# Queries of a chunk made one chunk earlier, row maxima spread over pairs two to seven, output bias moved into the projection

## What was changed

- The queries of chunk c + 2 are made within chunk c (those of chunk 1 still in pairs 0 and 1 of chunk 0): statistics after pair 3, normalization after pair 4, transposes in pair 5, projection in pair 6. They are written to device memory at once and read back after the last scores of chunk c. Chunk 2 makes no queries.
- The 32 row tiles for the next chunk's maxima are spread over pairs 1 to 6 in chunks 1 and 2, counted from zero (6, 5, 5, 6, 6, 4); in chunk 0 they stay at eight in each of pairs 3 to 6. The two first tiles of a pair stand ahead of its scores, except in the first pair that has tiles.
- VectorE forms the halves of the maxima in pair 6 rather than in pair 7.
- The output bias is no longer added to x on GpSimd (16 instructions of 128 x 256); it is split into three bf16 rows and added in the output projection by one bf16 matmul of 256 columns for each of the 16 tiles.
- TensorE's fillers (`keep_clock`, matmuls whose result nobody reads): six in pair 0 of chunks 1 and 2 go, eight in chunk 1 ahead of the positions of chunk 0 go, and eight are added in chunk 0 ahead of the first row tile.
- In pair 7 of chunks 1 and 2, the positions of the experts are computed after the value products of pair 6 rather than ahead of them. GpSimd's order in a chunk changes with it.

```diff
 PRE = 3
 
 
+ROW_TILES = ((0, 0, 0, 8, 8, 8, 8, 0), (0, 6, 5, 5, 6, 6, 4, 0))
+
+
+AHEAD = ({"spread": 3, "norm": 4, "xt": 5, "q": 6}, {"spread": 3, "norm": 4, "xt": 5, "q": 6})
+
+
+def fetch(step, c, j):
+
+    return c + 2 < NCH and AHEAD[min(c, 1)][step] == j
+
+
+def row_tiles(c, j):
+
+    t = ROW_TILES[min(c, 1)] if c + 1 < NCH else (0,) * PAIRS
+    return range(sum(t[0:j]), sum(t[0:j + 1]))
+
...
@@ misc_uses
     out = []
-    if c + 1 < NCH:
-        out += {0: [("xt", c + 1, 0), ("xt", c + 1, 1)], 1: [("q", c + 1, 0), ("q", c + 1, 1)],
-                7: [("m", c + 1)]}.get(j, [])
+    if c == 0:
+        out += {0: [("xt", 1, 0), ("xt", 1, 1)], 1: [("q", 1, 0), ("q", 1, 1)]}.get(j, [])
+    if fetch("xt", c, j):
+        out += [("xt", c + 2, 0), ("xt", c + 2, 1)]
+    if c + 1 < NCH and j == 7:
+        out += [("m", c + 1)]
+    if fetch("q", c, j):
+        out += [("q", c + 2, 0), ("q", c + 2, 1)]
     if c == 0 and j == 2:
...
-            def q_bounce(c):
+            def write_queries(c):
                 sp.wait_ge(s_ql, 2 * (c + 1))
-                for h in range(2 if c else 0):
+                for h in range(2):
                     sp.dma_start(qd[h][:, c * QC:(c + 1) * QC].rearrange("(k p) n -> p k n", p=P),
                                  qhl[:, h]).then_inc(s_qout, 16)
+
+            def read_queries(c):
                 sp.wait_ge(s_qout, 32 * (c + 1))
                 if c >= 2:
...
             for c in range(NCH):
-                if c + 1 < NCH:
-                    q_bounce(c + 1)
+                if c == 0:
+                    write_queries(1)
+                    read_queries(1)
                 if c >= 1:
                     x2_out(c - 1)
+                if c + 2 < NCH:
+                    write_queries(c + 2)
                 if c + 1 < NCH:
                     m_spread(c + 1)
+                if c + 2 < NCH:
+                    read_queries(c + 2)
             x2_out(NCH - 1)
 
 
...
+            steps = [0]
+
+            def then(ins):
+
+                steps[0] += 1
+                ins.then_inc(s_pool, 1)
+                pool.wait_ge(s_pool, steps[0])
+
+            def split_bias():
+
+                pool.wait_ge(s_side, 16 * 2)
+                for g in range(3):
+                    then(pool.tensor_copy(bpart[:], boB[:]))
+                    row = slice(32 * g, 32 * g + 1)
+                    then(pool.tensor_copy(bo3[row], bpart[row]))
+                    if g < 2:
+                        then(pool.tensor_tensor(boB[:], boB[:], bpart[:], ALU.subtract))
+                pool.memset(bpart[0:1].bitcast(U32), 0).then_inc(s_bo, 1)
 
...
-            add_bias(0)
-            add_bias(1)
+            split_bias()
             for c in range(NCH):
                 if c >= 1:
                     rsqrt(c - 1, ve2, rstd2, s_ve2, s_rstd2)
+                if c + 2 < NCH:
+                    rsqrt(c + 2, ve, rstd, s_ve, s_rstd)
...
                 if 1 <= c < NCH - 1:
                     bases(c - 1)
                     gates(c - 1)
-                    dispatch(c - 1, range(1))
-                if c + 2 < NCH:
-                    rsqrt(c + 2, ve, rstd, s_ve, s_rstd)
-                if 1 <= c < NCH - 1:
-                    dispatch(c - 1, range(1, QT))
+                    dispatch(c - 1, range(QT))
                     ids(c + 1)
-                if c + 2 < NCH:
-                    add_bias(c + 2)
...
-                    if c + 1 < NCH:
-                        if j == 0:
-                            turn("xt", xt, s_xt, c + 1, [(s_ql, 2 * (c + 1))])
-                        if j == 1:
-                            q_high(c + 1)
-                    if c >= 1 and not (c == NCH - 1 and j == 7):
+                    if c == 0 and j == 0:
+                        turn("xt", xt, s_xt, 1, [(s_ql, 2)])
+                    if c == 0 and j == 1:
+                        q_high(1)
+                    if fetch("xt", c, j):
+                        turn("xt", xt, s_xt, c + 2, [(s_ql, 2 * (c + 2))])
+                    if c >= 1 and j < 7:
                         post(c - 1, j)
                     if j == 7 and c + 1 < NCH:
                         m_rows(c + 1)
                     if j >= 1:
                         pv_out(c, j - 1)
+                    if fetch("q", c, j):
+                        q_high(c + 2)
+                    if 1 <= c < NCH - 1 and j == 7:
+                        post(c - 1, j)
...
-            def norm(c, src, st, mvt, vet, rs, out, s_v_, s_r, s_out, between=None):
+            def spread_of(src, st, mvt, vet, done):
 
                 for i in range(QT):
                     mark(dve.bn_stats(st[:, i, :], src(i)))
@@ -752,19 +787,27 @@
                 for i in range(QT):
                     mark(dve.bn_aggr(mvt[:, i, :], st[:, i, :]))
                 settle()
-                dve.tensor_scalar(vet[:].unsqueeze(2), mvt[:, :, 1:2], EPS, None, ALU.add).then_inc(s_v_, 1)
-                if between is not None:
-                    between()
-                dve.wait_ge(s_r, c + 1)
+                dve.tensor_scalar(vet[:].unsqueeze(2), mvt[:, :, 1:2], EPS, None, ALU.add).then_inc(done, 1)
+
+            def scaled(c, src, mvt, rs, out, ready, done):
+
+                dve.wait_ge(ready, c + 1)
                 for i in range(QT):
                     dve.tensor_scalar(out(i), src(i), mvt[:, i, 0:1], rs[:, i:i + 1], ALU.subtract,
-                                      ALU.mult).then_inc(s_out, 1)
-
-            def norm_x(c):
+                                      ALU.mult).then_inc(done, 1)
+
+            def x_spread(c):
+
                 dve.wait_ge(s_x[c], 16)
                 if c >= 1:
+                    dve.wait_ge(s_xn, QT * c)
+                spread_of(lambda i: x[:, c * QT + i, :], st6, mv, ve, s_ve)
+
+            def x_normed(c):
+
+                if c >= 1:
                     dve.wait_ge(full[turns[("xt", c - 1, 1)][0]], turns[("xt", c - 1, 1)][1] + 1)
...
 
-            def maxes(c, js):
-                for j in js:
-                    for i in range(QT):
-                        n = ((c - 1) * PAIRS + j) * QT + i
-                        dve.wait_ge(mx_full[n % 2], n // 2 + 1)
-                        dve.tensor_reduce(nm[:, i, 2 * j:2 * j + 2],
-                                          ps[:, MX[n % 2], 0:2 * KEYS].rearrange("p (h k) -> p h k", h=2),
-                                          AX.X, ALU.max, negate=True).then_inc(mx_free[n % 2], 1)
+            def maxes(c, tiles):
+                for g in tiles:
+                    j, i = divmod(g, QT)
+                    n = (c - 1) * PAIRS * QT + g
+                    dve.wait_ge(mx_full[n % 2], n // 2 + 1)
+                    dve.tensor_reduce(nm[:, i, 2 * j:2 * j + 2],
+                                      ps[:, MX[n % 2], 0:2 * KEYS].rearrange("p (h k) -> p h k", h=2),
+                                      AX.X, ALU.max, negate=True).then_inc(mx_free[n % 2], 1)
...
                     if g == 0:
-                        dve.wait_ge(s_xb, QT * (c + 1))
                         if c >= 1:
...
             for c in range(NCH):
                 for j in range(PAIRS):
-                    if c + 1 < NCH:
-                        if j == 1:
-                            q_low(c + 1)
-                        if 3 <= j <= 6:
-                            maxes(c + 1, (2 * j - 6, 2 * j - 5))
-                    if j == 7 and c + 1 < NCH:
+                    if c == 0 and j == 1:
+                        q_low(1)
+                    maxes(c + 1, row_tiles(c, j))
+                    if j == 6 and c + 1 < NCH:
                         m_halves(c + 1)
                     if c == 0 and j == 2:
                         own_values(1)
                     late = j in (2, 6, 7)
                     if late:
                         lows(c, j)
+                    if fetch("q", c, j):
+                        q_low(c + 2)
                     if c >= 1:
                         post(c - 1, j)
                     if not late:
                         lows(c, j)
-                if c + 2 < NCH:
-                    norm_x(c + 2)
+                    if fetch("spread", c, j):
+                        x_spread(c + 2)
+                    if fetch("norm", c, j):
+                        x_normed(c + 2)
             for j in range(PAIRS):
                 post(NCH - 1, j)
                 if j == 0:
@@ -1078,10 +1121,10 @@
...
-            def product(out, lhs, rhs):
+            def product(out, lhs, rhs, first_=True):
 
                 for k in range(KD):
-                    mm = pe.matmul(out, lhs(k), rhs(k), start=(k == 0), stop=(k == KD - 1))
+                    mm = pe.matmul(out, lhs(k), rhs(k), start=(first_ and k == 0), stop=(k == KD - 1))
                 return mm
 
...
-            def score_rows(c, js, tiles=range(QT)):
-
-                for j in js:
-                    for i in tiles:
-                        n = ((c - 1) * PAIRS + j) * QT + i
```

(109 more changed lines are left out.)

## The computation

```python
def block(x, ctx, mask, g_xattn, g_ffn, ...):
    q, k, v = layernorm(x) @ Wq.T + bq, ctx @ Wk.T + bk, ctx @ Wv.T + bv   # split into 16 heads
    scores = q @ k.T / sqrt(16)
    scores = where(mask == 0, -1e9, scores)
    x = x + tanh(g_xattn) * (softmax(scores) @ v @ Wo.T + bo)
    xf = layernorm(x)
    topv, topi = top_k(softmax(xf @ Wg), 2)          # gates: topv over its sum
    # each expert takes at most 538 tokens, in order of the tokens
    y = gelu(expert_in @ W1 + b1) @ W2 + b2
    return x + tanh(g_ffn) * (rows of y gathered per token, times the gates)
```

## The kernel as it stood

| | before |
|---|---|
| median of 3 runs | 522.87 us (519.06 to 522.98) |
| the profiled execution | 520.16 us |
| its span | 518.3 us |
| busy: TensorE (PE) / VectorE (DVE) | 424.7 / 327.8 us |
| busy: ScalarE (ACT) / GpSimd (POOL) | 157.5 / 164.3 us |
| mean granted clock of TensorE | 0.927 |

### One profiled run, no edit

The page is one execution under the profiler, slowest core; times in us unless marked ns, Lnnn a source line. Parts: engine busy times, 40 slices in busy tenths (PEclk is TensorE's granted clock), DMA queues, the critical chain, the costliest instruction groups (busy, mean ns, idle before and its releaser), DMA issues. The chain is left out here.

```text
span 518.3 us, 8948 instructions
## 1 busy us (share of the span) xinstructions
PE 424.7 (82%) x3475; PEld 323.1 (62%) x3484; DVE 327.8 (63%) x762; ACT 157.5 (30%) x343; POOL 164.3 (32%) x150
## 2 busy tenths in 40 slices
PE   2797798779869796887704799999999999999890
PEld 2343455456546463665502698888889898989790
DVE  2667788977877767767470484757576656667320
ACT  2203434433334232563000523233232414141400
POOL 5204300410076002700472025161607070527042
PEclk9989979998999887998856999999999999999995
DMA  8492516061724100210223207163636454433021
GB/s 239 103 226 99 146 43 250 19 187 50 286 61 143 41 1 19 84 42 1 72 85 94 86 9 202 41 175 75 167 84 133 117 125 123 93 113 36 9 27 17
DMA packets 45616, 50.85 MB, mean 98 GB/s; under 512 B 10532, under 2 KB 42026, under 8 KB 45348
## 3 DMA queue, kind: packets, MB, share of 16 engines
q1 hardware_dynamic: 25784, 28.76, 18.4%
q0 software_dynamic: 14480, 15.30, 13.8%
q10 hardware_dynamic: 5316, 6.30, 3.7%
HBM read 36.20 MB, written 18.20 MB: 105 GB/s over the span
## 5 line engine op out<-in xcount | busy, mean ns | idle before, releaser
L1354 PE MATMUL ps<-w,p 128*108 128x256 bf16 (+1 forms) x320 | 88.9, 278 | 0.0
L703 ACT ACTIVATE x<-ps,b1c 128x270 f32<-128x270 f32 x112 | 48.1, 482 | 128.8 <-PE ps L1332 128.8
L1352 PE MATMUL ps<-w,x 128*108 128x256 bf16 (+1 forms) x280 | 78.0, 278 | 2.2 <-DVE p L745 2.0
L1353 PE MATMUL ps<-qs,x 128*108 128x256 bf16 (+1 forms) x280 | 76.5, 273 | 0.0
L745 DVE TENSOR_TENSOR p<-x 128x538 bf16<-128x538 f32 x56 | 40.3, 720 | 47.1 <-ACT x L703 47.0
L1332 PE MATMUL ps<-ks,w 128*128 128x270 bf16 x256 | 66.7, 280 | 2.7 <-DVE ks L745 1.9
L1333 PE MATMUL ps<-ks,w 128*128 128x268 bf16 x256 | 65.8, 281 | 0.0
L548 POOL DMA_INDIRECT out_y<-ou,idt x20 | 40.6, 2029 | 79.1 <-DVE ou L1039 60.3
L548 POOL DMA_INDIRECT out_y<-xs,idt x20 | 40.5, 2023 | 72.2 <-DVE xs L1039 65.5
L745 DVE TENSOR_TENSOR pl<-p 103x1536 bf16<-103x1536 f32 x32 | 56.4, 1767 | 9.2 <-ACT p L603 9.2
L789 DVE TENSOR_REDUCE nm<-ps 128x2 f32<-128x308 f32 x96 | 42.8, 475 | 15.3 <-PE ps L1101 11.3
(11 more groups left out here) (141 smaller groups left out, 770.5 us busy)
## 6 DMA issues: line engine op xcount, KB each, us to landing
w<-in_W SPq DMA_DIRECT2D x12, 1024.0 KB, 7.0
expert_rows<-in_empty POOLq DMA_DIRECT2D x8, 546.4 KB, 5.2
w<-in_W ACTq DMA_DIRECT2D x4, 1024.0 KB, 7.9
xgbuf<-expert_rows SPq DMA_DIRECT2D x7, 438.8 KB
x<-in_x SPq DMA_DIRECT2D x4, 512.0 KB, 5.7
qs<-q_high SPq DMA_DIRECT2D x8, 256.0 KB, 3.8
out_y<-x SPq DMA_DIRECT2D x4, 512.0 KB, 3.4
qs<-q_low SPq DMA_DIRECT2D x4, 256.0 KB, 4.4
```

The lines of the kernel that those rows point to most:

```text
L703: act.activation(hrow(m)[:, w], ps[:, H_BANK[b], 0:(CA if ch == 0 else CB)], ACT.Gelu_apprx_tanh, bias=b1c[:, par, m:m + 1]).then_inc(h_fr ...
L1352: pe.matmul(o, hh, wh, start=(m == 0), stop=False)
L1353: pe.matmul(o, hh, wl, start=False, stop=False)
L1354: mm = pe.matmul(o, hlo, wh, start=False, stop=(m == HM - 1))
```

## Expected

VectorE and TensorE together were taken to bound the attention chunks, neither full because both idle in turn. Terms -8 - 5 + 1 + 3 + 1 = -8 us, about -10 with less waiting at the maxima: 513 us, range 506 to 520.

## Timing with the edit

Run time went down by 0.67%.

The changed kernel took 520.1 us (median of 20 runs, 513.99 to 527.09), the kernel before 521.73 us (20 runs, 519.06 to 523.27). The ratio is 0.9933, 95% interval 0.991 to 0.9956: 3.5 us of 522 gained, where about 10 were forecast. The ratio compares undisturbed executions alone, 12 of the changed kernel's 20 (their median is 518.3 us), since the other eight were over 1.5% slower than its fastest. From lowest to highest the changed kernel's times are three times as wide apart as before.

A forecast was written before the change was run, and what follows sets the result against it.

The forecast's parts named there:

- the returns: Costs set against the gains: chunk 0 plus 3 us, late read-back 1 us, bias matmuls about 1 us.
- Chunk 2, a gain of 8 us (11 before a discount): Chunk 2: without query work and with even maxima, 45 us, a gain of 11; 8 counted, since cross-engine chains remain.
- the halves of the maxima: Chunk boundaries: maxima turned a pair earlier mean less waiting, up to 3 us over two boundaries.
- Chunk 1, a gain of 5 us from the spread: Chunk 1: same work, but spread row tiles take 4 to 6 of VectorE's 11 idle us; 5 counted.
- Chunk 0, a cost of 3 us: Chunk 0: takes on chunk 2's query work while VectorE idles 10 of 47.5 us; plus 3 us.
- The late read-back, 1 us: Chunk 1, pair 1: may wait 1 to 2 us for chunk 2's queries, read back late; 1 counted.
- The strongest way to the other side: Late read-back delays first row tiles, chunk 0's packed pairs cost 6 us, gates' chain moves behind: 525 us.
- The bias matmuls, 1 us: TensorE: the added bias matmuls cost about 1 us.

## Looking back

### Why the prediction was wrong

The forecast was 513 us, in a range of 506 to 520. Measured were 520.1 us, and against the kernel before a gain of 3.5 us instead of about 10. The direction was right, and the largest gain came where it was forecast; the gain counted on for the spread did not come, and the returns were priced too low.

**The main cause.** What chunk 2 gained (14.2 us) was handed back in chunk 0 (9.2) and chunk 3 (4.2), and chunk 1, where 5 us were counted on the spread of the row tiles, gained nothing. The work on the queries costs its full price in its new place, pairs 5 and 6, which are full: cutting that work down in chunk 0 alone shortened the chunk by 4.8 us (53.2 to 48.4 us, granted clock 0.97 and 1.00), and cutting it down in chunk 1 alone shortened that one by 5.1 us (55.2 to 50.1 us, 0.90 and 0.91). In chunk 0 this is new work. In chunk 1 it was there before, in pairs 0 and 1, and was not free there either: these two pairs took 12.6 us with it in the kernel before and 5.7 without it when the row tiles were bunched again. With the move and without the spread chunk 1 took 53.6 us, against 56.1 before and 56.7 with both: what failed there was the spread.

**Chunk 2, a gain of 8 us (11 before a discount).** Up to 3 more were counted at the halves of the maxima. It gained 14.2 us: more than forecast. It loses the queries, and TensorE's wait for the halves (8.6 us over three boundaries) is gone everywhere. A part may be a shift into chunk 3, whose scores now start ahead of the router's last steps; chunks 2 and 3 together gained 10.0 us. The mechanism held, and the discount was too large.

**Chunk 1, a gain of 5 us from the spread.** This is the step that failed most. The chunk took 56.7 us against 56.1. I had taken 4 to 6 of VectorE's 11 idle microseconds as room that row tiles in pairs 1 and 2 would fill. Most of the idle time is not there. Chunk 1 of the kernel before, pairs 0 to 2 and then pairs 3 to 6 (the third and first figures of busy time are VectorE's and TensorE's):

```profile
92.71:110.84 18.13, 15.86 (x112) 10.47 (x112) 14.71 (x22) 9.05 (x17) 5.70 (x5) 1.00 0.31 77
110.84:139.38 28.54, 25.28 (x209) 15.82 (x208) 22.13 (x49) 8.97 (x19) 3.73 (x6) 0.88 0.53 181
```

VectorE is idle for 3.4 us in pairs 0 to 2 and for 6.4 in pairs 3 to 6, where it has its row tiles and waits 3.8 us for TensorE to make them; and TensorE, which must make the tiles too, has 2.3 us free in pairs 0 to 2. With the tiles bunched again, and nothing else altered, chunk 1 took 53.6 us, 3.1 less than with the spread, and chunk 2 2.9 more; with none in pair 3 chunk 1 took 56.0, and the 3.8 us that TensorE stands at its third tile of pair 3 moved to pair 4 and became 5.6. The row tiles have two banks, and both engines go in program order: where VectorE is in the residual and the second normalization, TensorE stands at its third tile, and VectorE waits for tiles later (7.0 us in chunk 1, 3.8 before). In these orders idle time was passed between the engines and not filled. Holding the clock in pair 3 gave 0.9 us. The whole kernel still lost 6.4 us with the tiles bunched again (526.4 against 520.0), but in chunk 3, which has none, and not where the spread was to help.

**Chunk 0, a cost of 3 us.** It cost 9.2 us. Up to 4.8 are the work of chunk 2's queries; I had laid it against 10 idle microseconds of VectorE, though TensorE's projection of 3.7 us stands between row tiles there. Most of the rest goes with the clock of its first pairs: granted 0.80 from 45 to 62 us in this trace, 1.00 before. Without an edit in chunk 0 it took 56.3 to 57.0 us in four executions with 0.80 or 0.90 in that stretch, and 53.2 in one with 1.00; with eight fillers there it took 53.5 to 54.5 in three, all at 1.00. This part comes and goes between executions.

**The late read-back, 1 us.** In chunk 1 TensorE waited 1.3 us for it, 0.8 before, so the count was near. But with a shorter chunk 0 the wait was 3.9 us at once.

**Chunk 3, not in the sum.** It got 4.2 us longer without any new work on VectorE (29.80 us both times). GpSimd scatters the rows of chunk 1 from 0.9 us after chunk 3's first exponential on, and not from 1.8 us ahead of it, since the router's steps follow later; behind them it stood 2.34 us at the token numbers before it took the root that the second normalization needs. With the root put ahead of that copy (and eight fillers in chunk 0) chunk 3 took 41.6 us, about its old length. The strongest way to the other side that the prediction named spoke of this chain, and the sum left it out.

**The bias matmuls, 1 us.** Not measured alone. From the start of chunk 0's output projection to the start of the next work the traces show 3.90 us with them (115.32 to 119.22) and 3.45 us before (106.02 to 109.47): 0.45 us in a chunk, 1.8 in all, where TensorE is not always the engine waited for.

What stays open: why the bunched order ran chunk 3 at a granted clock of 0.83 and 5.7 us longer, and how the price of the query work divides between the engines, and between the projection's length and its place in the order. Query work kept in pairs 0 and 1 beside spread tiles was not tried, since the row tiles of pair 1 need the queries.

### What to carry to other kernels

Price a piece of work by the stretch that it moves into, engine by engine, and set against it what the old stretch gives back: query work with 4.7 us on TensorE cost about 5 us in two chunks in which VectorE, the engine taken for the bound, had 10 us idle. Look in which pairs the idle time lies before it is counted as room: only 3.4 of 10.8 us lay where the tiles went. Between two engines that are tied by two buffers and program order, ask what each waits for, and whether a new order removes that wait or hands it on. When a stage gets shorter, look at which chain on a third engine did not get shorter with it: here GpSimd's scatter. With one reordered step on GpSimd that stage took 3.7 us less, more than the whole measured gain.

### What the runs showed of the hardware

- The same instructions in the same place ran at different clocks from one execution to the next. In six executions of kernels that share the changed kernel's start, TensorE stood 2.4 us ahead of its transposes in pair 0 of chunk 0; the granted clock from 45 to 62 us was 0.80 in one, 0.90 in three and 1.00 in two. With eight fillers in that stand 0.7 us of wait were left and the clock was 1.00, in three executions of three. In the stretch at 0.80 a 512-column matmul took 0.63 us instead of 0.38.
- VectorE's normalization of four 128 x 256 tiles took 1.40 us in the kernel before, and 1.81 us at the same place in the changed one, where GpSimd's first casts and copies of the bias run beside it (47.97 to 48.89 us, inside its 47.23 to 49.04). The Trainium skill, page "GPSIMD Engine Reference", section "Specifications", says that GpSimd's interfaces to the on-chip memory are shared with VectorE, with contention for some forms of VectorE's instructions. The 0.41 us agree with it; the overlap is seen here and was not tested.
- The expert part, whose code did not change, took 229.2 to 231.5 us in nine executions profiled and 235.8 in the tenth. In that one VectorE waited up to 3.8 us for scattered output rows to land before it could prepare the next expert's weights; in the kernel before that wait was 0.4 us.
